# A fused attention kernel: the transposes of the rounded h tile go behind the value products of the fourth step

## The chip, the cores and the metric

The kernel runs on one core of a Trainium2 chip. Its engines each work through their own queue of instructions in order and meet through semaphores: TensorE (PE) does matrix products and transposes into PSUM, VectorE (DVE) and ScalarE (ACT) read PSUM and write SBUF, GpSimd (POOL) works on SBUF only, SyncE (SP) issues transfers. The metric is the time of one execution on the device in microseconds. Before the change it was 2338.61 us, the median of 3 runs (2337.73 to 2339.71).

## The reference

The input x is 4 sequences of 1024 rows with 128 numbers each. The reference has two layers. The change lies in the first:

```python
xn = _layernorm(x, axis=-1)
x = x + _L0_attn_ref(xn, ...) + _L0_ffn_ref(xn, ...)

# attention, 16 heads of 64, causal, with one extra term in each denominator
scores = jnp.einsum('bhqd,bhkd->bhqk', Q, K) / math.sqrt(HEAD_DIM) + mask
z = jnp.exp(scores - m)                                   # m: the row maximum
S = z / (jnp.sum(z, axis=-1, keepdims=True) + ghost.reshape(1, -1, 1, 1))
A = jnp.einsum('bhqk,bhkd->bhqd', S, V)                   # the value products

# feed-forward with inputs and weights rounded to FP4 in blocks of 16
gate = fp4_linear(x, w_gate)
y = fp4_linear(x, w_up)
h = jax.nn.silu(gate) * y
return fp4_linear(h, w_down)                              # h is rounded here too
```

The second layer (eight blocks of linear attention and a mixture of eight experts) is not touched.

## The kernel before, in words

The first layer's attention runs as 32 turns, t = 0 to 31, one for each of 4 sequences and 8 pairs of heads. Each turn also carries one tile of 128 rows of the feed-forward, so that its small operations lie between those of the attention. The loop on each engine goes from t = -1 to 32, and turn t prepares turn n = t + 1.

In a turn PE computes twelve units of transposed scores, `scores(t, u)`; ACT turns each into probabilities (`exps`, L754), POOL masks those on the diagonal and adds them up, and PE multiplies them with the values (`values`, L616). For the next turn PE computes twelve sets of score rows, `rows(n, r)` (L575 to L584), of which DVE takes the row maxima (`maxes`, L850). A turn has an opening and five steps. In each step PE does `scores(t, 2 * step)`, two sets of rows of the next turn, `scores(t, 2 * step + 1)`, some small work, two units of value products, and more small work.

The small work that matters here is in step 4:

- `turn_neg(n, 0)` (L631): one transpose of the negated row maxima of the next turn. DVE spreads the result (`spread_neg`, L870).
- `ffn_turn_h(t)` (L674): three transposes of the rounded h tile of the feed-forward. POOL wrote that tile (`ffn_scale_back_h`, L1063). ACT copies the result to SBUF (`ffn_keep_h`, L802 and L804), ahead of `exps(t, 10)` in its own queue.
- `values(t, 6)` and `values(t, 7)` (L616).
- in turns with n even, `project_v(n, 1)` (L641 to L643); DVE reads its result (`keep_v`, L888).

In step 5 follow `scores(t, 10)`, `rows(n, 8)`, `rows(n, 9)`, `scores(t, 11)`, `values(t, 8)`, `values(t, 9)` and `ffn_down(t)` (L682), the product that uses the turned h tile.

The tile `work` in PSUM has two slots. Everything that PE produces for DVE or ACT, except the scores and the value products, goes into these slots in turn, in an order that the function `fills` lists; before PE writes a slot it waits until the engine that read the slot last has released it (`slots.wait_free`). In step 4 the order is rows 6, rows 7, neg, ffn_h, and then v where there is one. So L631 waits for the maximum over rows 6, and L674 for the maximum over rows 7. The slot of ffn_h goes next to rows 9 where n is odd and to rows 8 where n is even; these wait for ACT's copy of the h tile. In the last turn (t = 31) there is no next turn, and L674 waits for POOL's tile alone. The value products write the PSUM tile `av`, not a slot; units 6 and 7 wait for ACT's exponentials of units 6 and 7, and have no mask.

PE's matrix products take the array in three forms, which the rows of the trace show: 64\*128 (scores and rows, two at a time), 128\*64 (values and denominators, two at a time) and 128\*128 (transposes, projections and the feed-forward).

Of the kernel before, what the change touches and what calls it, by code (L numbers as in the profile page):

```python
# [404 lines left out]
def lives(t):  # L405
    return 0 <= t < TURNS


def second(t):

    return lives(t) and t % 2 == 1
# [25 lines left out]
def attention(nc, k, raw, x):  # L437
# [4 lines left out]
    with ExitStack() as ctx:  # L442
# [58 lines left out]
        def half(h):  # L501
            return slice(h * DH, h * DH + DH)
# [12 lines left out]
        def unit(u):  # L515

            g, j = (0, u) if u < TC else (1, u - TC)
            return g, j, max(j - g * TC, 0) * P
# [5 lines left out]
        def diagonal(u):  # L524
            g, j, c0 = unit(u)
            return j >= g * TC

        def masked_by(u):

            return sum(diagonal(v) for v in range(u + 1))  # L530
# [22 lines left out]
        def _(pe):  # L553
            def project(n, halved):
                p, b = n // 8 * 2 + n % 2, n % 8 // 2
                slots.wait_free(pe, "qk", n, halved)
                x = slice(b * SEQ + halved * CH, b * SEQ + halved * CH + CH)
                for which in range(2):
                    w = slice((which * PAIRS + p) * P, (which * PAIRS + p + 1) * P)
                    to = work[:, slots.at("qk", n, halved), which, :]  # L560
                    pe.matmul(to, w_hi[:, w], k.x_hi[:, x], start=True, stop=False)
                    pe.matmul(to, w_hi[:, w], k.x_lo[:, x], start=False, stop=False)
                    pe.matmul(to, w_lo[:, w], k.x_hi[:, x], start=False, stop=True).then_inc(projected.sem, 1)

            def rows(n, r):
                i, c = row(r)
                if r in (0, TC):
                    slots.wait_done(pe, "qk", n, r // TC)
                slots.wait_free(pe, "rows", n, r)
                width = min((i + 1) * P - c * CH, CH)  # L570
                par, q, key = n % 2, slice(i * P, i * P + P), slice(c * CH, c * CH + width)
                to = [work[:, slots.at("rows", n, r), h, 0:width] for h in range(2)]
                diag = i // TC == c
                for h in range(2):
                    pe.matmul(to[h], q_hi[half(h), par, q], k_hi[half(h), par, key], start=True, stop=False)  # L575
                for h in range(2):
                    pe.matmul(to[h], q_hi[half(h), par, q], k_lo[half(h), par, key], start=False, stop=False)  # L577
                if diag:
                    for part in range(2):
                        for h in range(2):  # L580
                            pe.matmul(work[:, slots.at("rows", n, r), h, width - P:width], raw.half[half(h), part, :],
                                      raw.later_k[half(h), part, :], start=False, stop=False)
                for h in range(2):
                    ins = pe.matmul(to[h], q_lo[half(h), par, q], k_hi[half(h), par, key], start=False, stop=True)  # L584
                ins.then_inc(rows_made.sem, 1)

            def scores(t, u):
                g, j, c0 = unit(u)
                par, key, q = t % 2, slice(j * P, j * P + P), slice(g * CH + c0, (g + 1) * CH)
                n = t * UNITS + u  # L590
                banks = [(2 * n + h) % 3 for h in range(2)]
                to = [st[:, bank, c0:CH] for bank in banks]
                if u in (0, TC):
                    slots.wait_done(pe, "neg", t, g)
                if n:
                    pe.wait_ge(exped.sem, 2 * n - 1)
                for h in range(2):
                    pe.matmul(to[h], k_hi[half(h), par, key], q_hi[half(h), par, q], start=True, stop=False)  # L598
                for h in range(2):
                    pe.matmul(to[h], k_lo[half(h), par, key], q_hi[half(h), par, q], start=False, stop=False)  # L600
                for h in range(2):
                    pe.matmul(to[h], k_hi[half(h), par, key], q_lo[half(h), par, q], start=False, stop=False)  # L602
                for h in range(2):
                    pe.matmul(to[h], raw.ones_r[half(h), :], neg_row[half(h), g, c0:CH],  # L604
                              start=False, stop=True).then_inc(scored.sem, 1)

            def values(t, u):
                g, j, c0 = unit(u)
                n = t * UNITS + u
                pe.wait_ge(exped.sem, 2 * n + 2)  # L610
                if diagonal(u):
                    pe.wait_ge(masked.sem, masked.at(t, masked_by(u)))
                if j == 0 and 2 * t + g:
                    pe.wait_ge(av_out.sem, 2 * t + g)
                for h in range(2):
                    ins = pe.matmul(av[half(h), c0:CH], v_sb[:, t // 2 % 2, j, t % 2 * P + h * DH:t % 2 * P + h * DH + DH],  # L616
                                    probT[:, n % RING, h, c0:CH], start=(j == 0), stop=(j == TC * (g + 1) - 1))
                ins.then_inc(valued.sem, 1)
# [9 lines left out]
            def turn_neg(t, g):  # L628
                slots.wait_free(pe, "neg", t, g)
                pe.wait_ge(steps.sem, steps.at(t, 2 + 3 * g))  # L630
                pe.transpose(work[:, slots.at("neg", t, g), 0, 0:P], raw.neg_cols[:, g, :].bitcast(F32), k.ident[:])\  # L631
                  .then_inc(turned.sem, 1)
# [24 lines left out]
            def ffn_turn_x(m):  # L657
                slots.wait_free(pe, "ffn_x", m)
                pe.wait_ge(x_pool.sem, x_pool.at(m, 4))
                pe.transpose(work[:, slots.at("ffn_x", m), 0, 0:P], fx_t[1][:], k.ident[:]).then_inc(x_turned.sem, 1)  # L660
# [9 lines left out]
            def ffn_turn_h(m):  # L670
                slots.wait_free(pe, "ffn_h", m)
                pe.wait_ge(hq_done.sem, m + 1)
                for j, (at, w) in enumerate(IC):
                    ins = pe.transpose(work[0:w, slots.at("ffn_h", m), 0, j * P:(j + 1) * P], fh_t[1][:, at:at + w],  # L674
                                       k.ident[:])
                ins.then_inc(h_turned.sem, 1)
# [9 lines left out]
            for t in range(-1, TURNS + 1):  # L686
                n, now, then = t + 1, lives(t), lives(t + 1)

                if now:
                    scores(t, 0)  # L690
                    rows(t, 10)
                    rows(t, 11)
                    scores(t, 1)
                if then:
                    project(n, 0)
                    project(n, 1)
                if lives(t - 1):
                    values(t - 1, 10)
                    values(t - 1, 11)

                for step in range(1, 6):
                    if now:
                        scores(t, 2 * step)
                    if then:
                        rows(n, 2 * step - 2)
                        rows(n, 2 * step - 1)
                    if now:
                        scores(t, 2 * step + 1)
                    if step == 1 and now:
                        turn_neg(t, 1)  # L710
                    if step == 1 and lives(t - 1):
                        denominators(t - 1, 1)
                    if step == 3 and now:
                        denominators(t, 0)
                    if step == 4 and then:
                        turn_neg(n, 0)
                    if step == 4 and now:
                        ffn_turn_h(t)
                    if now:
                        values(t, 2 * step - 2)  # L720
                        values(t, 2 * step - 1)
                    if step == 2 and then:
                        ffn_turn_x(n)
                    if step == 3 and then:
                        ffn_up(n)
                    if step == 5 and now:
                        ffn_down(t)
                    if step == 2 and second(t - 1):
                        output(t - 1, 1)
                    if step in (3, 4) and then and n % 2 == 0:  # L730
                        project_v(n, step - 3)
                    if step == 5 and second(t):
                        output(t, 0)
# [1598 lines left out]
```

## Time and profile before

| | |
|---|---|
| median of 3 runs | 2338.61 us |
| the profiled execution | 2336.92 us |
| its span, first to last instruction | 2335.1 us |
| PE busy in the span | 2155.7 us (92%) |
| DVE busy | 1798.0 us (77%) |
| ACT busy | 1484.4 us (64%) |
| POOL busy | 1599.4 us (68%) |

The attention takes the stretch from about 64 us to 1306 us. A row of the timeline gives the start of a group of like instructions, how long it lasted, the engine, line, operation and tiles, and how many there are; a bracket at its end gives idle time before it and what ended that. A matrix product's duration includes the time to run through the array, so products that follow each other closely overlap: the distance from start to start is what a product costs the queue.

### The profile page before, as it was taken

How to read it: one execution, taken by the hardware profiler on the slowest of the kernel's cores; microseconds unless marked ns; L12 is line 12 of the kernel's file. 1: busy time of each engine (PE TensorE's matmuls, PEld its weight loads, DVE VectorE, ACT ScalarE, POOL GpSimd, SP SyncE). 2: the span in 40 equal slices, each digit the busy share in tenths (PEclk: the TensorE clock that was granted, in tenths of full speed). 3: DMA queues.
4: the chain of work that ended last, by engine and by line, in shares of the span. 5: the costliest groups of instructions: out<-in, count | busy, mean ns of one | idle time of the engine just before them, and what ended most of it. 6: DMA issues, size and time to landing. Idle time of an engine off the chain costs nothing. (4 is left out here: it accounts for less than half of the span.)

```text
span 2335.1 us, 42500 instructions
## 1 busy us (share of the span) xinstructions
PE 2155.7 (92%) x13914; PEld 1436.5 (62%) x13914; DVE 1798.0 (77%) x4371; ACT 1484.4 (64%) x2611; POOL 1599.4 (68%) x1763
## 2 busy tenths in 40 slices
PE   3999999999999999999999669999999999996994
PEld 2666666666666666666666346666666666664883
DVE  6777777777777777777787558888888898885995
ACT  4545554555455545554555458888888898896883
POOL 5666766676667666766777537887888878883663
PEclk9999999999999999999999869999999999998997
DMA  5000000000000000000000110000000000001554
GB/s 178 28 3 3 4 4 2 2 4 4 2 3 4 4 3 2 4 4 2 3 1 2 28 31 11 16 16 15 16 11 19 16 11 15 7 8 33 161 165 143
DMA packets 59059, 57.50 MB, mean 25 GB/s; under 512 B 9952, under 2 KB 44192, under 8 KB 58720
## 3 DMA queue, kind: packets, MB, share of 16 engines
q1 hardware_dynamic: 52800, 42.54, 6.1%
q0 software_dynamic: 4992, 10.30, 1.3%
q10 hardware_dynamic: 1056, 2.10, 0.3%
q8 instruction: 102, 1.67, 0.3%
q14 instruction: 109, 0.89, 0.1%
HBM read 36.31 MB, written 18.60 MB: 24 GB/s over the span
## 5 line engine op out<-in xcount | busy, mean ns | idle before, releaser
L754 ACT ACTIVATE probT<-score_t 128x512 f32<-128x512 f32 (+3 forms) x768 | 335.0, 488 | 491.2 <-PE score_t L604 486.9
L1022 POOL TENSOR_TENSOR prob_sum<-prob_sum,probT 128x1024 f32<-128x1024 f32 (+3 forms) x256 | 416.3, 1626 | 49.8 <-ACT probT L754 26.8
L850 DVE TENSOR_REDUCE neg_part<-work 128x2 f32<-128x1024 f32 (+3 forms) x256 | 250.2, 1020 | 99.1 <-PE work L584 99.1
L616 PE MATMUL av<-probT,v_sb 128*64 128x512 f32 (+3 forms) x1536 | 286.9, 494 | 0.0
L1631 PE MATMUL l_bank<-l_h,l_w 128*128 128x512 f32 x512 | 230.4, 593 | 1.0 <-ACT l_x L1735 1.0
L1763 DVE TENSOR_SCALAR l_xhat<-l_bank,l_mv,l_rstd 128x128 f32<-128x128 f32 x512 | 173.0, 400 | 48.3 <-POOL l_rstd L1523 42.9
L616 PEld LDWEIGHTS av<-probT,v_sb 128*64 128x64 f32 x1536 | 98.8, 136 | 149.3 <-issue 104.3
L1680 ACT ACTIVATE l_h<-l_bank,l_col 128x512 f32<-128x512 f32 x256 | 175.1, 686 | 22.8 <-PE l_bank L1598 21.5
L1029 POOL TENSOR_TENSOR prob_sum<-probT 128x768 f32<-128x768 f32 x64 | 136.1, 2126 | 54.0 <-ACT probT L754 54.0
L850 DVE TENSOR_REDUCE neg_max<-work 128x2 f32<-128x256 f32 (+3 forms) x128 | 103.2, 825 | 85.0 <-PE work L584 85.0
L1014 POOL TENSOR_SCALAR_AFFINE_SELECT probT<-probT 128x256 f32<-128x256 f32 x256 | 119.5, 467 | 68.6 <-ACT probT L754 68.6
L1595 PE MATMUL l_bank<-l_x_hi,l_w_hi 128*128 128x512 f32 x256 | 156.2, 610 | 1.5 <-DVE l_x_hi L1815 0.8
L598 PE MATMUL score_t<-q_high,k_high 64*128 64x512 f32 (+3 forms) x768 | 153.0, 392 | 3.4 <-ACT probT L754 3.4
L1523 POOL TENSOR_TENSOR l_rstd<-l_var,l_power 128x4 f32<-128x4 f32 x128 | 146.3, 1143 | 10.7
L584 PE MATMUL work<-k_high,q_low 64*128 64x512 f32 (+3 forms) x768 | 152.0, 388 | 0.0
L1631 PEld LDWEIGHTS l_bank<-l_h,l_w 128*128 128x128 f32 x512 | 92.4, 190 | 93.1 <-issue 91.8
L1998 POOL DMA_INDIRECT parts<-e_y_rows,e_to_row x92 | 92.9, 1010 | 77.5 <-ACT e_y_rows L2078 55.9
L575 PE MATMUL work<-k_high,q_high 64*128 64x512 f32 (+3 forms) x768 | 134.6, 344 | 2.3 <-DVE k_low L879 1.1
L577 PE MATMUL work<-k_low,q_high 64*128 64x512 f32 (+3 forms) x768 | 134.5, 343 | 0.0
L600 PE MATMUL score_t<-q_high,k_low 64*128 64x512 f32 (+3 forms) x768 | 133.9, 343 | 0.0
L604 PE MATMUL score_t<-neg_row,ones_r 64*128 64x512 f32 (+3 forms) x768 | 133.8, 342 | 0.0
L602 PE MATMUL score_t<-q_low,k_high 64*128 64x512 f32 (+3 forms) x768 | 133.3, 341 | 0.0
(301 smaller groups left out, 6103.2 us busy)
## 6 DMA issues: line engine op xcount, KB each, us to landing
e_w_raw<-in_e_w SPq DMA_DIRECT2D x46, 256.0 KB, 2.9
sorted_rows<-sink SPq DMA_DIRECT2D x1, 6072.0 KB, 19.1
e_rows<-sorted_rows SPq DMA_DIRECT2D x23, 264.0 KB, 3.3
l_w<-in_l_w SPq DMA_DIRECT2D x16, 256.0 KB, 2.7
resid<-in_x SPq DMA_DIRECT2D x4, 512.0 KB, 8.1
ffn_x_raw<-in_x SPq DMA_DIRECT2D x32, 64.0 KB, 1.8
out<-resid SPq DMA_DIRECT2D x8, 256.0 KB, 2.3
w_raw<-in_wqkv SPq DMA_DIRECT2D x1, 1536.0 KB, 8.4
```

What stands on the lines that cost most here:

```text
L584: ins = pe.matmul(to[h], q_lo[half(h), par, q], k_hi[half(h), par, key], start=False, stop=True)
L598: pe.matmul(to[h], k_hi[half(h), par, key], q_hi[half(h), par, q], start=True, stop=False)
L616: ins = pe.matmul(av[half(h), c0:CH], v_sb[:, t // 2 % 2, j, t % 2 * P + h * DH:t % 2 * P + h * DH + DH], probT[:, n % RING, h, c0:CH], st ...
L754: act.activation(probT[:, n % RING, h, c0:CH], st[:, (2 * n + h) % 3, c0:CH], ACT.Exp, scale=SCALE)\
L850: slots.release(dve.tensor_reduce(to.rearrange("p h a -> p (h a)"), work[:, slots.at("rows", n, r), :, 0:width], AX.X, ALU.max, negate=Tru ...
L1022: pool.tensor_tensor(to, to, slot, ALU.add).then_inc(summed.sem, 1)
L1029: pool.tensor_tensor(to, first[:, :, c0:CH], slot, ALU.add).then_inc(summed.sem, 1)
L1523: pool.tensor_tensor(rstd[s][:, r, :], var[s][:, r, :], power[:], ALU.pow).then_inc(rs[s].sem, 1)
L1595: pe.matmul(to[:], w1_hi[u][:, w], x1_hi[:, r, :], start=True, stop=False)
L1631: ins = pe.matmul(bank[SHORT][:], w2_sb[u_(m)][:, f, :], h[:, f, :], start=(f == 0), stop=(f == FC - 1))
L1680: act.activation(h[:, f, :], bank[F1 + f % 2][:], ACT.Gelu_apprx_tanh, bias=one(m, BF + f))\
L1763: ins = dve.tensor_scalar(xhat[s][:, r, at], b_[:, at], mv[s][:, r, t, 0:1], rstd[s][:, r, t:t + 1], ALU.subtract, ALU.mult)
```

## The change

In step 4, `ffn_turn_h(t)` is issued behind `values(t, 6)` and `values(t, 7)` instead of ahead of them. Nothing else is changed; the order of the slots stays as it was, and the queues of DVE, ACT, POOL and SP hold the same instructions in the same order.

```diff
                     if step == 4 and then:
                         turn_neg(n, 0)
-                    if step == 4 and now:
-                        ffn_turn_h(t)
                     if now:
                         values(t, 2 * step - 2)
                         values(t, 2 * step - 1)
+                    if step == 4 and now:
+                        ffn_turn_h(t)
                     if step == 2 and then:
                         ffn_turn_x(n)
```

PE's queue in step 4 of a turn with n odd (t = 0; `neg_cols` are the negated maxima, `ffn_h_tmp` the rounded h tile, `av` the sum of the value products), with what leaves a place as - and what comes to one as +:

```order
 L604 MATMUL score_t<-neg_row,ones_r 128x384 x2
 L631 MATMUL work<-ident,neg_cols 128x128
+L616 MATMUL av<-probT,v_sb 64x512 x4
 L674 MATMUL work<-ident,ffn_h_tmp 128x128 x2
 L674 MATMUL work<-ident,ffn_h_tmp 96x128
-L616 MATMUL av<-probT,v_sb 64x512 x4
 L598 MATMUL score_t<-q_high,k_high 128x256 x2
 L600 MATMUL score_t<-q_high,k_low 128x256 x2
```

The four value products (eight in the trace, where each float32 product is two) come to stand between the two transposing steps, and the three transposes of h now stand right ahead of the next scores.

The same place in a turn with n even (t = 1), where the projection of values follows:

```order
 L604 MATMUL score_t<-neg_row,ones_r 128x384 x2
 L631 MATMUL work<-ident,neg_cols 128x128
+L616 MATMUL av<-probT,v_sb 64x512 x4
 L674 MATMUL work<-ident,ffn_h_tmp 128x128 x2
 L674 MATMUL work<-ident,ffn_h_tmp 96x128
-L616 MATMUL av<-probT,v_sb 64x512 x4
 L641 MATMUL work<-w_hi,x_hi 128x256
 L642 MATMUL work<-w_lo,x_hi 128x256
```

Here the transposes of h come to stand ahead of the projection, which uses the array in the same form as they do.

## Rows read from the trace of the kernel before

**Rows 1.** Busy time by engine from 72 to 1250 us: stretch, length, busy (count)

```profile
core 0: us, PE busy (x) PEld busy (x) DVE busy (x) ACT busy (x) POOL busy (x), PEclk, DMA share, GB/s
72.00:1250.00 1178.00, 1162.23 (x9458) 763.33 (x9459) 879.56 (x1344) 610.56 (x1276) 801.49 (x831) 1.00 0.01 3
```

**Rows 2.** PE's waits, 50 to 1350 us: total, times, longest

```profile
PE work L674 <- DVE neg_part L850: 8.3, 31, 0.3
...
PE score_t L598 <- ACT probT L754: 3.4, 5, 0.8
```

**Rows 3.** Who waited for line 850's maxima: total, times

```profile
  PEld work L674: 14.2, 31
```

**Rows 4.** Timeline of PE, step 4 and 5 of a turn with n odd

```profile
327.46 0.34 PE L602 MATMUL score_t<-q_low,k_high 64*128 64x384 f32 x2
327.63 0.34 PE L604 MATMUL score_t<-neg_row,ones_r 64*128 64x384 f32 x2
328.06 0.33 PE L631 MATMUL work<-ident,neg_cols 128*128 128x128 f32 x1
328.66 0.55 PE L674 MATMUL work<-ident,ffn_h_tmp 128*128 128x128 f32 x3 [0.27 <-DVE neg_part L850]
329.14 1.94 PE L616 MATMUL av<-probT,v_sb 128*64 128x512 f32 x8
331.01 0.38 PE L598 MATMUL score_t<-q_high,k_high 64*128 64x256 f32 x2
...
331.47 0.28 PE L604 MATMUL score_t<-neg_row,ones_r 64*128 64x256 f32 x2
...
332.28 0.34 PE L575 MATMUL work<-k_high,q_high 64*128 64x384 f32 x2
...
333.16 0.27 PE L602 MATMUL score_t<-q_low,k_high 64*128 64x128 f32 x2
333.27 0.27 PE L604 MATMUL score_t<-neg_row,ones_r 64*128 64x128 f32 x2
333.48 0.65 PE L616 MATMUL av<-probT,v_sb 128*64 128x512 f32 x2
```

**Rows 5.** Timeline of PE, step 4 of the next turn, n even

```profile
365.89 1.94 PE L616 MATMUL av<-probT,v_sb 128*64 128x512 f32 x8
367.76 0.38 PE L641 MATMUL work<-w_hi,x_hi 128*128 128x256 f32 x1
367.99 0.28 PE L642 MATMUL work<-w_lo,x_hi 128*128 128x256 f32 x1
368.10 0.29 PE L643 MATMUL work<-w_hi,x_lo 128*128 128x256 f32 x1
```

**Rows 6.** Timeline of PE, one transpose between value products and scores, step 2

```profile
352.66 0.33 PE L660 MATMUL work<-ident,ffn_x_tmp 128*128 128x128 f32 x1
352.92 0.50 PE L598 MATMUL score_t<-q_high,k_high 64*128 64x512 f32 x2
```

**Rows 7.** Timeline of DVE in the stretch of rows 4

```profile
326.78 1.82 DVE L850 TENSOR_REDUCE neg_part<-work 128x2 f32<-128x1024 f32 x2 [1.46 <-PE work L584]
328.52 0.68 DVE L870 TENSOR_TENSOR neg_row<-work,tile_mask 128x512 fp32r<-128x512 f32 x1
```

**Rows 8.** Timeline of ACT in the stretch of rows 4

```profile
329.25 0.38 ACT L802 ACTIVATE ffn_h_turned<-work 128x256 f32<-128x256 f32 x1 [0.29 <-PE work L674]
329.53 0.27 ACT L804 ACTIVATE ffn_h_turned<-work 96x128 f32<-96x128 f32 x1
331.86 0.66 ACT L754 ACTIVATE probT<-score_t 128x256 f32<-128x256 f32 x2 [2.06 <-PE score_t L604]
```

**Rows 9.** Timeline of PE in the last turn, step 4

```profile
1290.25 0.34 PE L604 MATMUL score_t<-neg_row,ones_r 64*128 64x384 f32 x2
1291.29 0.52 PE L674 MATMUL work<-ident,ffn_h_tmp 128*128 128x128 f32 x3 [0.71 <-POOL ffn_h_tmp L1063]
...
1293.61 0.39 PE L598 MATMUL score_t<-q_high,k_high 64*128 64x256 f32 x2
```

## The prediction, made before the changed kernel ran

> **What bounds the kernel now.** I read the busy shares of the attention stretch first, then PE's list of waits, then the timeline of the place that the change touches, engine by engine.
>
> From 72 to 1250 us PE is busy for 1162 of 1178 us; DVE comes next with 880 [rows 1]. So in the attention PE's queue sets the time: what PE does not stand still for is time won, unless the stop comes back at a later place. The list of waits has one entry that repeats in every turn: the transposes of the h tile, L674, wait for DVE's row maxima, 31 times, 8.3 us in all, never more than 0.3 us at once. The next largest wait of PE in the attention is 3.4 us, and it occurs only five times [rows 2].
>
> The timeline shows why [rows 4, 7]. PE issues L631 at 328.06 and could go on at once, but L674 needs the slot whose reader is the second of two maxima; that pair ends at 326.78 + 1.82 = 328.60. L674 starts at 328.66, right behind it. Behind L674 in the same queue stand the value products, which need neither that slot nor DVE. They are work that PE could have done in the stop.
>
> The 8.3 us are a lower count of the stop. A transpose is counted busy for its whole way through the array (0.33 us for L631), though the queue moves on sooner. By starts, L631 to L674 is 0.60 us. One transpose without a wait behind it, L660, lets the next product start after 0.26 us, and that includes a change of the array's form [rows 6]. The weight loads of L674, which overlap less, show 14.2 us of waiting in the same 31 turns [rows 3]. So the stop lies between 8.3 and 14.2 us, and 31 times 0.60 - 0.17 = 0.43 us gives 13.3 us. The 0.17 is the 0.26 of L660 less a change of form, priced next.
>
> **The change, part by part.** It removes and adds no instruction. On PE, in 32 turns, eight value products (as the trace counts them) go ahead of three transposes. I work out the length from the start of L631 to the first product behind the group, before and after, from starts alone.
>
> What a change of form costs: in step 5 L602 to L604, both 64\*128 and 128 columns, is 0.11 us; L604 to L616, which changes the form, is 0.21 [rows 4]. So a change costs 0.10. The first product behind one is slower too: L641 to L642 takes 0.23, L642 to L643 0.11 [rows 5].
>
> In the 16 turns with n odd (t = 0, 2, ... 30), before: L631 at 328.06 to L598 at 331.01 is 2.95 us, made of 0.60 to L674, 0.48 for the three transposes up to the first value product, and 1.87 for the value products up to L598 [rows 4]. After: L631 to the value products is a transpose followed by a change of form, 0.26 as for L660 [rows 6]; the value products followed by a change of form are 1.87 as now; the three transposes followed by a change of form are 0.48 as now. Together 2.61, a gain of 0.34 us. That already holds one change of form more than before, because L631 and L674 no longer stand side by side. Sixteen turns give 5.4 us.
>
> In the 15 turns with n even (t = 1, 3, ... 29) the group is followed by L641, which has the form of the transposes. Here the group of transposes saves its change of form (0.10), and the first L641 no longer stands behind one (0.23 becomes about 0.11) [rows 5]. The gain is 0.34 + 0.10 + 0.12 = 0.56 us; I take 0.54, since the first step after the three transposes is not seen anywhere in this trace. Fifteen turns give 8.1 us.
>
> In the last turn there is no L631, and L674 stands still for POOL, 0.71 us [rows 9]. L604 starts at 1290.25; two of 384 columns take 0.17 [rows 4] and the change of form 0.10, so the value products can start at 1290.52, the transposes at 1292.39 and L598 at 1292.87. Before it started at 1293.61: a gain of 0.74.
>
> The sum is 5.4 + 8.1 + 0.7 = 14.2 us.
>
> Not shown by the trace before are the pairs L631 to L616 and L616 to L674, and L674 with L641 behind it. For L631 to L616 the bounds are 0.20 (the last part of the 0.48, taking 0.14 for each of the first two transposes) and the whole 0.60, which would be no gain at all; the nearest row is L660's 0.26, and I take it. For L616 to L674 the neighbours are L616 to L598 and L616 to L641, the same 1.87 [rows 4, 5]. With every bound at its bad end the gain falls to about 3 us, with every one at its good end it is 16.
>
> Is what follows on time? The slot of L674 is free at 328.60; L674 now starts at 328.06 + 0.26 + 1.87 = 330.19, so the wait for DVE is covered by 1.6 us of value products. ACT's copy of the turned tile ends 1.14 us after L674's start (328.66 to 329.53 + 0.27) [rows 4, 8], so at 331.33. Two things come behind the copy. The exponentials of unit 10 stand behind it in ACT's queue; their scores are ready at 331.86 - 0.34 = 331.52, which leaves 0.2 us. The second set of rows of step 5 needs the copied slot where n is odd; it now starts at 332.28 - 0.34 = 331.94, which leaves 0.6 us. Where n is even twelve projections stand in between and the margin is larger. So no new stop is due, but both margins are well under a microsecond.
>
> The Trainium skill, "TensorEngine Tiling (Array Packing)", section Tiling Modes, speaks against the change: switching the tiling mode drains the TensorE. The trace agrees that a switch costs something, at the 0.10 us above. If each of the 16 added switches cost a whole transpose (the 0.33 us of L631) instead, the gain would be 16 x 0.23 = 3.7 us less.
>
> **The rivals.**
>
> A. The stop goes and nothing comes back: 2336.92 - 14.2 = 2322.7 for the profiled execution. The median of the runs is 1.7 us above that execution, so 2338.61 - 14.2 = 2324.4 us.
>
> B. Only what the list of waits counts comes back, 8.3 us, and 0.7 in the last turn: 2329.6 us. For it: that is the profile's own count. Against: a transpose is counted busy longer than it holds the queue, and the weight loads show more.
>
> C. The wait moves. PE comes 0.3 to 0.5 us earlier to step 5, and what it meets there was only just on time: the maxima, ACT's copy, the release of v. For it: in step 4 DVE and PE run in step to a few hundredths, L631 itself starting 0.43 us behind L604 where 0.27 would do. Against: DVE is idle 1.46 us before the maxima, waiting for PE [rows 7], so these chains start from PE's own products and move with them. The time would stay within 0.2% of now, about 2336 us.
>
> D. Slower: ACT's copy becomes the bound. It now comes 1.5 us later in the turn, in front of the exponentials of unit 10, and rows 9 wait for it. It decides from the point where the copy is more than 0.6 us later than I work out. Were it 2 us late, the 16 odd turns would lose 1.4 us and gain 0.34, 17 us in all; even if the even turns kept all of their 8 us, the end would be near 2347 us. The Trainium skill, "TensorE: Matmul & The Clock Gate", section Part 1, says that ScalarE is a strict FIFO, so a late copy does hold the exponentials. Against it: ACT is idle for 2.06 us before them [rows 8], and only 0.65 us of copying has to fit there.
>
> **How the numbers follow.** A 0.60, B 0.22, C 0.14, D 0.04. What a measurement of this kernel can tell from no change is 0.2%, 4.7 us. A and B lie beyond that, C within, D on the other side; a little of C may be a gain beyond 4.7 us and a little of it a loss, which leaves faster 0.85, the same 0.11, slower 0.04. The range of 2321 to 2334 us takes in the good end of the unknown pairs (16 us gives 2322.6, with the spread of the runs 2321), all of B, and half of the way from B to C.
>
> **What would show it right or wrong.** In the changed profile L616 starts about 0.26 us behind L631 and L674 about 1.87 us behind that, with no idle time given to DVE; PE's list of waits has no L674 entry for L850 or L1063; the distance from the L616 behind L631 to that of the next turn, now 365.89 - 329.14 = 36.75 us from n odd to n even [rows 4, 5], is shorter by about 0.34; all of the gain lies in the attention. The forecast is wrong if L631 to L616 is near 0.6 (the stop was not DVE's slot), if L575 or L598 of step 5 shows a wait of about 0.3 us for ACT (C or D), or if the turn is shorter in step 4 and longer elsewhere by as much.

## The result, and the profile after the change

The changed kernel took 2321.56 us (median of 4 runs, 2318.8 to 2325.8) against 2338.57 us before; the ratio is 0.9929 with a 95% interval of 0.9917 to 0.9941, a gain of 17 us (14 to 19). The forecast was 2324.4 us, a gain of 14.2. Two more comparisons of the same kernel, below, gave 0.9942 and 0.9931. By the ratios the three gains are 16.6, 13.6 and 16.1 us, some 15 us on the mean, and 14.2 lies within each of the three intervals. The profiled execution was the slowest of the first four (2325.8 us, span 2324.0).

Busy time from 72 to 1250 us, with the columns of [rows 1]:

```profile
72.00:1250.00 1178.00, 1170.24 (x9563) 772.00 (x9563) 896.01 (x1355) 616.16 (x1288) 812.81 (x835) 1.00 0.01 3
```

PE is busy for 8 us more of this stretch than in [rows 1]; every engine gets more done in it. PE's list of waits from 50 to 1350 us starts with rows of the later stages; the first of the attention is the one that stood second in [rows 2]:

```profile
PE route_bank L1182 <- ACT rows L1224: 5.0, 2, 3.6
PE route_bank L1210 <- DVE hit_both L1292: 3.4, 1, 3.4
PE score_t L598 <- ACT probT L754: 3.4, 5, 0.8
```

L674 is not in the list any more, neither for DVE's maxima nor for POOL, and the attention has no new row. PE in step 4 and 5 of the turn of [rows 4]:

```profile
323.05 0.34 PE L604 MATMUL score_t<-neg_row,ones_r 64*128 64x384 f32 x2
323.48 0.33 PE L631 MATMUL work<-ident,neg_cols 128*128 128x128 f32 x1
323.74 1.94 PE L616 MATMUL av<-probT,v_sb 128*64 128x512 f32 x8
325.61 0.55 PE L674 MATMUL work<-ident,ffn_h_tmp 128*128 128x128 f32 x3
326.09 0.39 PE L598 MATMUL score_t<-q_high,k_high 64*128 64x256 f32 x2
...
327.36 0.33 PE L575 MATMUL work<-k_high,q_high 64*128 64x384 f32 x2
```

Start to start: L631 to L616 0.26, L616 to L674 1.87, L674 to L598 0.48, together 2.61 us where [rows 4] had 2.95. From here to the L616 behind L631 of the next turn (360.14, below) it is 36.40 us, where the prediction read 36.75. L604 to L631 is 0.43 as before: that wait, for the first of the two maxima, was not touched. ACT in the same turn, against [rows 8]:

```profile
326.19 0.39 ACT L802 ACTIVATE ffn_h_turned<-work 128x256 f32<-128x256 f32 x1 [1.82 <-PE work L674]
326.47 0.27 ACT L804 ACTIVATE ffn_h_turned<-work 96x128 f32<-96x128 f32 x1
326.94 0.66 ACT L754 ACTIVATE probT<-score_t 128x256 f32<-128x256 f32 x2 [0.20 <-PE score_t L604]
```

The copy ends 0.20 us before the scores of unit 10 are ready, and 0.62 us before rows 9 start (327.36). The next turn, n even, against [rows 5]:

```profile
359.89 0.33 PE L631 MATMUL work<-ident,neg_cols 128*128 128x128 f32 x1
360.14 1.94 PE L616 MATMUL av<-probT,v_sb 128*64 128x512 f32 x8
362.01 0.55 PE L674 MATMUL work<-ident,ffn_h_tmp 128*128 128x128 f32 x3
362.31 0.36 PE L641 MATMUL work<-w_hi,x_hi 128*128 128x256 f32 x1
362.52 0.28 PE L642 MATMUL work<-w_lo,x_hi 128*128 128x256 f32 x1
```

L674 to L642 is 0.51 us; without a change of form between them the projection starts 0.30 behind the transposes, where the value products started 0.48 behind them. But the first L641 still takes 0.21 up to L642, though no change of form stands ahead of it any more. And the last turn, against [rows 9]:

```profile
1274.79 0.34 PE L604 MATMUL score_t<-neg_row,ones_r 64*128 64x384 f32 x2
1275.06 1.94 PE L616 MATMUL av<-probT,v_sb 128*64 128x512 f32 x8
1276.93 0.55 PE L674 MATMUL work<-ident,ffn_h_tmp 128*128 128x128 f32 x3
1277.40 0.39 PE L598 MATMUL score_t<-q_high,k_high 64*128 64x256 f32 x2
```

L604 to L598 is 2.61 us where it was 3.36; the wait for POOL is gone.

Nothing else in the turns moved. Each unit of scores ends with L604; from the start of one unit's L604 to the next unit's, all of the difference to the kernel before lies between units 9 and 10, the stretch with step 4's small work. It is on the mean 0.34 us shorter with n odd, 0.50 with n even, 0.75 in the last turn. The other distances kept within 0.03 us of those before.

### The profile page after: what moved, and what is told of

The parts are those of the page before. It is cut to its first block and busy times, and to the rows that moved or that the text cites. A ratio compares the mean times of both kernels' runs of the same rounds, so it can differ in the third digit from the quotient of the medians.

```text
span 2324.0 us, 42500 instructions
## 1 busy us (share of the span) xinstructions
PE 2150.6 (93%) x13914; PEld 1434.2 (62%) x13914; DVE 1807.1 (78%) x4371; ACT 1486.7 (64%) x2611; POOL 1609.9 (69%) x1763
## 5 line engine op out<-in xcount | busy, mean ns | idle before, releaser
L616 PE MATMUL av<-probT,v_sb 128*64 128x512 f32 (+3 forms) x1536 | 286.9, 494 | 0.0
L616 PEld LDWEIGHTS av<-probT,v_sb 128*64 128x64 f32 x1536 | 98.8, 136 | 147.4 <-issue 95.6
L598 PE MATMUL score_t<-q_high,k_high 64*128 64x512 f32 (+3 forms) x768 | 153.4, 392 | 3.4 <-ACT probT L754 3.4
L1998 POOL DMA_INDIRECT parts<-e_y_rows,e_to_row x92 | 101.3, 1101 | 73.5 <-ACT e_y_rows L2078 51.8
L575 PE MATMUL work<-k_high,q_high 64*128 64x512 f32 (+3 forms) x768 | 134.4, 343 | 2.5 <-DVE k_low L879 1.2
L604 PE MATMUL score_t<-neg_row,ones_r 64*128 64x512 f32 (+3 forms) x768 | 134.2, 342 | 0.0
```

The costliest lines, as they stand in the source:

```text
L1998: pool.indirect_dma_start(k.parts[:, :], bass.IndirectOffsetOnAxis(ap=to_row[:, u, t:t + 1], axis=0), ys[:, u % 2, t, :], None).then_inc(l ...
```

## The experiments

All runs were timed against the kernel before on the same chip. "First to last L631" is read from the trace of each run; it spans 31 of the 32 turns' step 4 and leaves out the last turn's and what lies ahead of and behind the attention. For the kernel before and the changed kernel, first traces, it comes from these rows (the two times are the first and the last start):

```profile
L631 PE MATMUL work<-ident,neg_cols x64: 327/328/330, 64.1 to 1275.1; 128*128 128x128 f32 x64
L631 PE MATMUL work<-ident,neg_cols x64: 328/328/329, 62.2 to 1259.7; 128*128 128x128 f32 x64
```

| kernel | median us | before us | ratio (95% interval) | first to last L631, us |
|---|---|---|---|---|
| before, first trace | | | | 1211.0 |
| before again | 2338.96 | 2338.24 | 1.0009 (1.0000 to 1.0019) | 1211.5 |
| changed, first trace | 2321.56 | 2338.57 | 0.9929 (0.9917 to 0.9941) | 1197.5 |
| changed again | 2322.93 | 2338.24 | 0.9942 (0.9928 to 0.9956) | 1198.7 |
| changed, third | 2322.53 | 2338.04 | 0.9931 (0.9917 to 0.9945) | 1198.4 |
| only n odd | 2333.28 | 2338.24 | 0.9983 (0.9973 to 0.9993) | 1205.8 |
| only n even | 2330.23 | 2338.24 | 0.9967 (0.9955 to 0.9979) | 1204.0 |
| split | 2328.94 | 2337.50 | 0.9962 (0.9950 to 0.9975) | 1205.3 |
| late | 2342.34 | 2337.50 | 1.0017 (1.0007 to 1.0028) | 1214.1 |
| short maximum | 2321.55 | 2337.50 | 0.9932 (0.9919 to 0.9945) | 1195.1 |
| neg behind too | 2331.24 | 2337.50 | 0.9972 (0.9960 to 0.9983) | 1206.0 |
| denominators behind | 2319.53 | 2338.04 | 0.9916 (0.9903 to 0.9930) | 1191.6 |

**The same kernels again.** Nothing edited.

> The kernel before, unchanged, once more, for a second trace of it. In the first traces the stretch from the first instruction to the first L631 was 2.0 us shorter after the change, and the experts' part about 4 us longer, though the change touches neither. Theory 1: those two are scatter from run to run; here the attention between the first and the last L674 takes 1195.9 us as before, within 0.2, and the parts ahead of it and behind it differ from the first trace by some us. Rival: they belong to the order; then this trace repeats the first one's parts ahead and behind within 0.3 us, and its time is 2338.6 within 1 us.

> The changed kernel, unchanged, once more. Theory 1: first to last L674 takes 1182.0 us again, 13.9 less than before, and the last turn holds 0.75 of it; the whole time is 14 us below the kernel before, plus or minus 3 of scatter from the parts ahead and behind. Rival: the change is worth 17 us, and the 3 us beyond the sum are as steady as the attention's part (ratio 0.9927 with an interval narrower than 0.0006 to each side).

> The changed kernel a third time, beside the run above on the same chip. Theory 1: 14.2 us below the kernel before, give or take 3; in the trace first to last L674 takes 1182 to 1183 us, and the parts ahead of the attention and behind it differ from the two traces before by up to some 4 us. Rival: the attention's part itself varies by that much.

The attention's part hardly varies: 1211.0 and 1211.5 before, 1197.5, 1198.7 and 1198.4 after, a difference of 13.1 us on the mean. Still, the bounds of the expectations were too narrow: first to last L674 was 1195.9 and 1196.4 us before, where 0.2 of difference was allowed, and 1182.0, 1183.1 and 1182.8 after. More variation lies around this part. In the first trace of the kernel before, PE's granted clock had fallen for a part of the stretch ahead of the attention; from 54 to 62 us, columns as in [rows 1]:

```profile
54.00:62.00 8.00, 6.21 (x37) 4.71 (x39) 3.21 (x6) 1.04 (x2) 0.42 (x2) 0.79 1.05 381
```

In the changed kernel it had not:

```profile
54.00:62.00 8.00, 6.21 (x49) 4.62 (x49) 4.62 (x7) 1.04 (x2) 0.00 (x0) 1.00 1.05 384
```

A granted clock of 0.79 is a mean of the two levels, 1.2 and 2.4 GHz. The first L631 came at 64.1 us there and at 62.2 here. But the kernel before, run again, had 1.00 and 62.0, and the run with only the even turns moved had 0.57 and 64.5: the fall is not of the order. In the second trace of the kernel before the clock fell in the last turn instead (0.53 from 1290.0 to 1293.6 us), and that turn's value products of step 4 took 3.56 us from start to start instead of 1.87. The second layer is no better a witness: from its first product (L1581) to the end of the span took 995.7 us in the changed kernel's first trace, 987.7 in its second, 990.3 and 991.1 before. Theory 1 held as to where the scatter lies. The kernel before against itself came out at 1.0009, 2 us, so a difference of that size in the times says nothing. The 17 us of the first comparison can be 14 and scatter; what lies above the 13.8 us that the attention's traces give (13.1, and 0.75 of the last turn) is not explained.

**One kind of turn at a time.** The edit for n odd; the run for n even has `n % 2 == 0`.

```diff
-                    if step == 4 and now:
+                    if step == 4 and now and not (then and n % 2 == 1):
                         ffn_turn_h(t)
                     if now:
                         values(t, 2 * step - 2)
                         values(t, 2 * step - 1)
+                    if step == 4 and now and then and n % 2 == 1:
+                        ffn_turn_h(t)
```

> Only the 16 turns whose next turn is odd have the transposes of h behind the value products; the others, and the last turn, are as before. Theory 1 (the stop of 0.43 us goes, one change of the array's form of 0.10 us is added): 0.34 x 16 = 5.4 us less than the kernel before, 2333.2. Rival (a change of form costs nothing, the stop is all): 0.43 x 16 = 6.9 us. Rival (only the 8.3 us that the list of waits counts): 0.27 x 16 = 4.3 us. In the trace, L674 of an odd turn to L674 of the next stays shorter in one kind of interval only.

> Only the 15 turns whose next turn is even have the transposes of h behind the value products. Theory 1 (the stop of 0.43 us goes, and the transposes and the projection behind them, in one form of the array, save 0.11 us at the first product): 0.54 x 15 = 8.1 us less than the kernel before, 2330.5. Rival (the stop is all, the form counts for nothing): 0.43 x 15 = 6.5 us. With the run of odd turns and the last turn's 0.75 the parts add up to 14.2 us under theory 1.

First to last L631 fell by 5.4 us with the odd turns and by 7.2 with the even ones (against the mean of the two traces before), where 5.4 and 8.1 were due. The times agree, -4.0 us (-6.3 to -1.6) and -7.7 (-10.5 to -4.9), but do not tell the theories apart; the parts of the trace do for the odd turns, where 4.3 and 6.9 were the rivals' figures. For the even turns the trace stands between 6.5 and 8.1: from unit 9 to unit 10 they gained 0.49 us each, more than the rival's 0.43 and less than the 0.54 counted on. In each run the list of waits kept L674 for the turns left as they were; first the run with the odd turns moved, then the one with the even turns:

```profile
PE work L674 <- DVE neg_part L852: 4.0, 15, 0.3
PE work L674 <- DVE neg_part L852: 4.3, 16, 0.3
```

**Transposes between the two value units.**

```diff
+                    if now:
+                        values(t, 2 * step - 2)
                     if step == 4 and now:
                         ffn_turn_h(t)
                     if now:
-                        values(t, 2 * step - 2)
                         values(t, 2 * step - 1)
```

> The transposes of h stand between the two units of value products of step 4, values 6 ahead of them and values 7 behind. One unit is 0.95 us of work, more than the stop of 0.43 us, so DVE's maximum is in time; but there are two changes of the array's form more than in the changed kernel. Theory 1: L631 to the first product behind the group is 0.26 + 1.00 + 0.48 + 1.00 = 2.74 us against 2.94 before and 2.61 changed (next turn odd), a gain of 0.20 in each of 31 turns and 0.6 in the last one, 6.8 us less than the kernel before, 2331.6. Rival (only the stop counts): 14 us less, as the changed kernel.

PE in a turn with n odd:

```profile
325.08 0.33 PE L631 MATMUL work<-ident,neg_cols 128*128 128x128 f32 x1
325.34 1.08 PE L616 MATMUL av<-probT,v_sb 128*64 128x512 f32 x4
326.35 0.55 PE L674 MATMUL work<-ident,ffn_h_tmp 128*128 128x128 f32 x3
326.82 1.08 PE L616 MATMUL av<-probT,v_sb 128*64 128x512 f32 x4
327.83 0.39 PE L598 MATMUL score_t<-q_high,k_high 64*128 64x256 f32 x2
```

2.75 us from L631 to L598, no wait, and first to last L631 5.9 us shorter than before. The stop is gone just as in the changed kernel; the added changes of form take back somewhat over half of the gain. The expectation counted two of them more than in the changed kernel in every turn. That is so with n even, where they cost 0.33 us from unit 9 to unit 10; with n odd it is one more, and it cost 0.14 (2.75 against 2.61). The time, -8.9 us (-11.7 to -5.8), holds the 6.8 and not the 14.

**Transposes behind the scores of unit 10.**

```diff
                     if now:
                         scores(t, 2 * step)
+                    if step == 5 and now:
+                        ffn_turn_h(t)
                     if then:
                         rows(n, 2 * step - 2)
```

(and the call in step 4 removed)

> The transposes of h stand behind the scores of unit 10, right ahead of the rows of step 5, so ACT's copy of them (ended 1.14 us after they start, 0.06 for the signal) has less to hide behind. Where the next turn is even, rows 8 take the copied slot and are due 0.48 us after the transposes start: a stop of 0.7 us, and 0.4 us for changes of form, 15 times. Where it is odd, rows 9 are due some 1.3 us after: no stop, 0.2 to 0.3 for changes of form, 16 times. Theory 1: 14 less than the kernel before for the stop that is gone, 21 more: near 2345, and a wait of L575 for L804 of ACT in 15 turns only. Rival (the copy has slack enough anywhere in the turn): about 2331, no such wait.

PE in a turn with n even:

```profile
367.93 0.55 PE L674 MATMUL work<-ident,ffn_h_tmp 128*128 128x128 f32 x3
369.11 0.50 PE L575 MATMUL work<-k_high,q_high 64*128 64x512 f32 x2 [0.63 <-ACT ffn_h_turned L804]
```

The list of waits has it 15 times:

```profile
PE work L575 <- ACT ffn_h_turned L804: 9.5, 15, 0.6
```

L674 to L575 is 1.18 us, as worked out. This is what rival D describes, brought about by a longer move: the copy on ACT becomes the stop once the transposes move far enough. The time is above the kernel before, by 4.0 us (1.6 to 6.5), not by 7: theory 1's mechanism, with 3 us too many in the price. First to last L631 is 2.8 us longer than before: a turn with n even is 0.32 us longer, one with n odd 0.12 shorter. The copy also holds the exponentials of unit 10 in the odd turns:

```profile
329.56 0.28 PE L604 MATMUL score_t<-neg_row,ones_r 64*128 64x256 f32 x2
330.64 0.26 ACT L804 ACTIVATE ffn_h_turned<-work 96x128 f32<-96x128 f32 x1
330.80 0.65 ACT L754 ACTIVATE probT<-score_t 128x256 f32<-128x256 f32 x2
```

In the changed kernel these exponentials start 0.39 us behind L604 (326.55 and 326.94), here 1.24 behind, and PE's list has no new row for it: L598's wait for ACT stands there five times as before, 3.8 us instead of 3.4.

**A shorter maximum, in the order of before.**

```diff
-    work[:, slots.at("rows", n, r), :, 0:width], AX.X, ALU.max,
+    work[:, slots.at("rows", n, r), :, 0:16 if r == 7 else width], AX.X, ALU.max,
```

> The order of the kernel before. The second of DVE's two maxima in step 4, over rows 7, reads 16 of 256 columns of each head and leaves the others out, so it ends about 0.5 us sooner; nothing else is changed. Theory 1 (the stop is the slot that this maximum releases): L631 to L674 falls from 0.60 to 0.17 us and 13.3 us go, 2325; the even turns' 0.11 and the last turn's 0.75 stay unclaimed. Rival (the 0.60 us belong to two transposing steps next to each other on PE): L631 to L674 stays 0.60, and the time 2338.

PE in a turn with n odd:

```profile
322.46 0.33 PE L631 MATMUL work<-ident,neg_cols 128*128 128x128 f32 x1
322.62 0.49 PE L674 MATMUL work<-ident,ffn_h_tmp 128*128 128x128 f32 x3
323.05 1.94 PE L616 MATMUL av<-probT,v_sb 128*64 128x512 f32 x8
```

DVE there:

```profile
321.18 1.32 DVE L850 TENSOR_REDUCE neg_part<-work 128x2 f32<-128x1024 f32 x2 [1.46 <-PE work L584]
```

With the pair of maxima at 1.32 instead of 1.82 us, L631 to L674 is 0.16. So the stop was the slot that DVE released, and nothing in PE. It was worth more than thought: the three transposes take 0.43 instead of 0.48 as well, now that the first of them follows without a stop. That the stop is the reason isn't shown: in the last turn before, behind a longer stop (0.71 us), they took 0.45 (1291.29 to 1291.74). 0.49 x 31 = 15.2 us, against 16.1 in first to last L631 and 15.9 (12.9 to 18.9) in the time.

**The transpose of the negated maxima goes behind too, in turns with n odd.**

```diff
-                    if step == 4 and then:
+                    if step == 4 and then and not (now and n % 2 == 1):
                         turn_neg(n, 0)
                     if now:
                         values(t, 2 * step - 2)
                         values(t, 2 * step - 1)
+                    if step == 4 and now and n % 2 == 1:
+                        turn_neg(n, 0) if then else None
                     if step == 4 and now:
                         ffn_turn_h(t)
```

(on DVE `spread_neg(n, 0)` goes behind `normalised(t, 0)` in these turns; its line is L872 in this kernel)

> The changed kernel, and where the next turn is odd the transpose of the negated maxima (L631) also goes behind the value products, right ahead of those of h; on DVE the spreading of its result goes behind the normalisation in those turns. Theory 1: L604 to L598 was 0.43 + 0.26 + 1.87 + 0.48 = 3.04 us in the changed kernel and becomes 0.27 + 1.87 + 0.17 + 0.42 = 2.73, since L631's own wait of 0.16 and a change of form go: 0.31 x 16 = 4.9 us below the changed kernel, near 2319. The spread ends just when rows 8 need its slot (0.04 us late). Rival (that slot becomes the stop): rows 8 wait for DVE's L870 by more than 0.3 us, and the time is that of the changed kernel or above.

The rival won. PE's list of waits and, below, PE and DVE in a turn with n odd:

```profile
PE work L575 <- DVE neg_row L872: 4.2, 16, 0.3
PE work L682 <- DVE neg_part L852: 4.2, 3, 1.4
```

```profile
327.01 0.28 PE L604 MATMUL score_t<-neg_row,ones_r 64*128 64x256 f32 x2
327.57 0.50 PE L575 MATMUL work<-k_high,q_high 64*128 64x512 f32 x2 [0.27 <-DVE neg_row L872]
324.71 2.20 DVE L899 TENSOR_TENSOR av_sb<-av_raw,rden 128x512 f32<-128x512 f32 x1
326.83 0.68 DVE L872 TENSOR_TENSOR neg_row<-work,tile_mask 128x512 fp32r<-128x512 f32 x1
327.44 1.87 DVE L933 TENSOR_SCALAR ffn_sigmoid<-ffn_gate_up 128x352 f32<-128x352 f32 x1
```

PE did gain the 0.31 us in step 4 (L604 to L598 is 2.73). But the normalisation on DVE (L899) took 2.20 us where the changed kernel's 1.6 was counted on, the spread ended at 327.51, and rows 8, due 0.11 behind L604, at 327.12, started at 327.57. In three turns DVE's row statistics for the second layer (L147 and L150) came on top, and L682 waited up to 1.4 us. First to last L631 is 7.8 us longer than in the changed kernel: 16 turns lose some 0.24 (0.45 late and 0.10 for a slower first product, less the 0.31), three lose 4.2 together.

**Denominators behind the value products of step 1.**

```diff
-                    if step == 1 and lives(t - 1):
-                        denominators(t - 1, 1)
                     ...
                     if now:
                         values(t, 2 * step - 2)
                         values(t, 2 * step - 1)
+                    if step == 1 and lives(t - 1):
+                        denominators(t - 1, 1)
```

> The changed kernel, and in step 1 the denominators (L624) go behind the value products of that step instead of ahead of them. They have the same form of the array as the value products, and in the changed kernel they stand still for DVE's maximum behind L631: L631 to L624 is 0.465 us where 0.26 would do. Theory 1 (the same cure at another place): 0.2 us in each of 31 turns, 6.2 us below the changed kernel, near 2317. Rival (the delay of the denominators comes back on ACT): they end 1.6 us later, their logarithm and exponential with them, and hold ACT's exponentials of unit 4 by some 0.7 us; scores of unit 5 then wait for L754 in every turn, and the time is that of the changed kernel, 2323, or above.

PE in step 1 of the changed kernel:

```profile
303.22 0.33 PE L631 MATMUL work<-ident,neg_cols 128*128 128x128 f32 x1
303.69 1.08 PE L624 MATMUL work<-prob_sum,ones 128*64 128x512 f32 x4
```

and with the denominators behind:

```profile
302.06 0.33 PE L631 MATMUL work<-ident,neg_cols 128*128 128x128 f32 x1
302.32 1.72 PE L616 MATMUL av<-probT,v_sb 128*64 128x512 f32 x8
303.88 1.03 PE L624 MATMUL work<-prob_sum,ones 128*64 128x512 f32 x4
```

0.47 became 0.26 us, the attention has no new row in the list of waits, and first to last L631 is 6.6 us shorter than the mean of the changed kernel's three traces (6.2 due). A part of the rival's delay on ACT did come: in this turn the exponentials of unit 4 start 1.77 us behind the unit's first product (304.83 to 306.60), 1.31 in the changed kernel (306.20 to 307.51). No product waits for it. The time is 0.9916 of the kernel before; beside the 0.9931 of the changed kernel on the same chip the intervals overlap, so that this version beats the kernel before is shown by the times, and that it beats the changed kernel by the trace alone.

## Why the prediction was right

- **PE's queue sets the time of the attention.** Right. What was taken from PE's queue came out in the turn: odd turns, even turns, split and denominators gave 5.4, 7.2, 5.9 and 6.6 us by the trace where 5.4, 8.1, 6.2 and 6.2 were due. The exception is the negated maxima, where the stop came back at a later place.
- **The stop is the slot that DVE's second maximum releases, and it is longer than the list of waits says.** Right, by the short maximum. The list counted 8.3 us, the argument from starts 13.3; shortening the maximum gave 15 to 16. L631 to L674 fell by the 0.43 that was counted. What the 13.3 left out is 0.05 us a turn in the three transposes themselves. The changed kernel doesn't get that back: its transposes, behind the value products, take 0.48 as before. Rival B, the list's own count, is out.
- **A change of form costs 0.10, and 0.12 more at the first product behind it.** Right in sum, wrong in part as to what costs it. With n odd split holds one change more than the changed kernel and costs 0.14, with n even two more and 0.33. But the slower first product doesn't belong to the change of form alone: in the changed kernel the first L641 stands behind products of its own form and still took 0.21 instead of the 0.11 foreseen. What it does belong to is open. If each added change had cost a whole transpose (0.33 us instead of 0.10), the split would have been a loss with n odd: 2.75 + 2 x 0.23 = 3.21 us against 2.95 before. The Trainium skill, "TensorEngine Tiling (Array Packing)", section Tiling Modes, says that a switch of the mode drains the TensorE and gives no price; here it was well below a whole transpose.
- **The unknown pairs.** L631 to L616 is 0.26, as L660 had it. L674 to L641 and L641 to L642 are 0.30 and 0.21, where 0.38 and 0.11 had been worked out: two misses that cancel, so the even turns' term came out near its size by some luck. From unit 9 to unit 10 it was 0.50 us instead of 0.54, 7.6 us instead of 8.1 in fifteen turns.
- **Nothing comes back behind.** Right, with the margins as worked out: 0.20 us before the exponentials, 0.62 before rows 9. Rivals C and D do not happen in the changed kernel. The margin before the rows is a real bound: late uses up the one before rows 8, and PE stands still 0.63 us in every even turn. The margin before the exponentials is not: late overruns it by 0.85 us in the odd turns, and PE doesn't wait for it.
- **The sum.** 14.2 us; the attention by the trace 13.1 (first to last L631) and 0.75 (last turn), 13.8 together. The medians of the three comparisons lie 17.0, 15.3 and 15.5 us apart, and the ratios have intervals of some 3 us to each side. What lies above 14 is not explained by the order; the traces show only that the parts around the attention vary by that much from run to run.

## What to carry to other kernels

Where an engine that sets the time waits for a buffer, look at what stands behind the waiting instruction in its queue: work that needs neither the buffer nor its reader can go ahead, and a wait shorter than that work is gone. Count the stop from start to start against the same pair without a wait, not from the idle column. Then count what the new neighbours cost, and how much later the moved step's own readers get their input: the same move one step further was a loss.

## What the runs showed of the hardware

A DVE operation that works in SBUF alone showed a wait as a duration. In the changed kernel's trace the normalisation (L897) took 0.68 to 0.69 us in the 32 places where it started outside POOL's additions to `prob_sum`. In the 32 where it started inside one it took 1.2 to 1.6 us, and each ended 0.54 to 0.55 us behind the end of POOL's addition. In the run with the negated maxima `ffn_sigmoid`'s clamp (L933) does the same: it took 0.33 us in 16 turns and 1.85 to 1.87 in the 16 where it started inside such an addition, and each of these ended 0.20 us behind it. In the changed kernel it never started inside one and took 0.54 us at most. POOL in the turn shown there:

```profile
324.00 2.36 POOL L1026 TENSOR_TENSOR prob_sum<-prob_sum,probT 128x1024 f32<-128x1024 f32 x1
327.26 1.84 POOL L1026 TENSOR_TENSOR prob_sum<-prob_sum,probT 128x768 f32<-128x768 f32 x1
```

The additions end at 326.36 and 329.10, the normalisation (324.71 + 2.20) at 326.91 and the clamp (327.44 + 1.87) at 329.31. So starting the normalisation earlier only made it longer, and the spread behind it came late. The Trainium skill, "GPSIMD Engine Reference", section 1. Specifications, says that POOL shares its SBUF interfaces with VectorE, and that they contend when a VectorE instruction has two SBUF inputs or runs in a 2-port mode. The normalisation has two inputs in SBUF, and its trace agrees; which mode the clamp ran in no run shows, and none took POOL's work away. A reorder on DVE is not priced by an operation's duration at its old place.
